# A graph attention layer on one core: prologue and first boundary in another order, and the residual added by transfers

## The chip, the cores and the metric

The kernel runs on one core of one Trainium2 chip. Five engines with queues of their own share the work: TensorE (PE) multiplies, VectorE (DVE) and ScalarE (ACT) work element by element, GpSimd (POOL) helps and issues some of the transfers, SyncE (SP) issues the stream of the adjacency matrix. They wait for each other through semaphores. The metric is the device time of one execution in microseconds (us).

## What is computed

```python
h = jnp.maximum(_layernorm(x, axis=-1), 0.0)          # x: 4096 x 128, float32
h = h @ W                                             # 128 x 128
s1 = h @ a1;  s2 = h @ a2
e = leaky_relu(s1[:, None] + s2[None, :], 0.2)
scores = where(adj > 0, e, -9e15)                     # adj: 4096 x 4096, int32
h_prime = softmax(scores, axis=1) @ h
out = x + elu(h_prime)
```

(The two layers of the reference stand under one name here; the layer norm has no learned scale.)

## The kernel before

**Tiling.** The 4096 nodes are 32 blocks of 128. The output nodes are taken in S = 4 super-tiles of ST = 8 blocks (1024 nodes); each super-tile goes over all T = 32 blocks of neighbours. For one block VectorE makes weights (`weights`, L809): the larger of a row factor and a column factor, times the adjacency, for 128 neighbours by 1024 output nodes. The last block of a super-tile is made in two halves (L802, L805). PE multiplies them with `gs`, the features times a column factor, which is kept as a high and a low 16-bit part: per block and bank of PSUM one product of 258 columns (L435) and one of 129 (L438), eight banks in all. Weights lie in a ring of WR = 8 buffers; the adjacency blocks, 512 KB each, come through a ring of R = 16 slots. SyncE asks for a block when VectorE's weights and ScalarE's bit test of the slot's old block are done.

**Prologue.** Eight groups of four blocks of x are normalised (`normalise`, VectorE L722 and GpSimd L316), turned on PE (`turn`, L362), rectified on ScalarE (`rectify`, L530, into yT), multiplied with W (L401, group number g) and read back (`read_h`, L537). A running minimum of s2 over the first groups is needed for the column factors: VectorE reduces it (`low`, L774), PE turns it behind group LOW_AT = 4 (L414), VectorE reduces again (L779) to `bias_v`. The row factors of super-tile 0 are turned on PE and copied from PSUM to `cp` by VectorE (`c_copy`, twice 512 columns, L729). `g_high` (ScalarE, L547) makes the high part of g for a block, `g_low` (VectorE, L816) the low part. `mean_rows` needs a product on PE (L457), a copy on ScalarE (L600) and a correction on VectorE (L835). The row factors of the other super-tiles go through a scratch tensor in memory and are broadcast into `cp` by GpSimd's queue (L324).

**Super-tile 0** makes its g on the way: ScalarE a high part per block ahead of time, VectorE `weights` and `g_low` in turn. PE takes blocks 0 to 3 in the banks that are free first (EARLY_BANKS), then the mean, then the other banks, where it waits for the mean's correction, then block by block in pairs. The last LAST0 = 2 blocks are taken in quarters of two banks, so that the first banks are finished sooner.

**Boundaries.** When super-tile s is done, ScalarE copies the high sums to `acc` (`copy_high`, L613, two halves, behind the bit test of jb = COPY_AT = 5, that is the third one), VectorE adds the low sums (`add_low`, L847, two halves, behind block ADD_AT = 2) and takes the reciprocal. PE may start the first four banks of s + 1 after the first addition and the others after the second. Later in s + 1 ScalarE applies exp and relu (L626, L628, behind jb = 9 to 15), VectorE combines them to `en` behind block OUT_AT = 20 (L861), GpSimd adds x (L329) and writes 512 KB of output (L332). The last super-tile has an ending of its own in quarters (L660, L883 to L900). The queues keep the order in which the code is written, so whatever stands behind a waiting instruction of an engine waits too. What GpSimd does for the super-tiles:

```python
with pool.Fori(0, S - 1) as s:
    pool.wait_ge(elu_ready, s + 1)
    nc.gpsimd.tensor_tensor(res[:, :, :], en[:, :, :], xs[:, bass.ds(s * ST, ST), :], ALU.add).then_inc(en_free, 1)
    pool.wait_ge(en_free, s + 1)
    pool.dma_start(out_v[:, bass.ds((s + 1) * ST - ST, ST), :], res[:, :, :]).then_inc(out_done, 16)
    pool.wait_ge(out_done, s * 16 + 16)
```

Of the kernel before, what the change touches and what calls it, by code (L numbers as in the profile page):

```python
# [21 lines left out]
def gat_kernel(nc: bass.Bass, x: bass.AP, adj: bass.AP, adjT: bass.AP, W: bass.AP, wT: bass.AP, a: bass.AP,  # L22
# [42 lines left out]
    GB0 = 4  # L65
    LOW_AT = 4
    LAST = 4
    LAST0 = 2
    WARM = 30
# [3 lines left out]

    COPY_AT, ELU_AT, ADD_AT, OUT_AT = 5, (9, 11, 13, 15), 2, 20
    TINY = 2.0 ** -76
# [13 lines left out]
    with ctx:  # L89
# [3 lines left out]
        def sem(name):  # L93
            return ctx.enter_context(nc.semaphore(name))
# [106 lines left out]
        c_turned = sem("c_turned")  # L201
        c_copied = sem("c_copied")
        rows_turned = sem("rows_turned")
# [16 lines left out]
        elu_ready = sem("elu_ready")  # L220
        en_free = sem("en_free")
        acc_free = sem("acc_free")
# [74 lines left out]
        def _(pool):  # L297
# [27 lines left out]

            with pool.Fori(0, S - 1) as s:

                pool.wait_ge(elu_ready, s + 1)
                nc.gpsimd.tensor_tensor(res[:, :, :], en[:, :, :], xs[:, bass.ds(s * ST, ST), :],  # L329
                                        ALU.add).then_inc(en_free, 1)  # L330
                pool.wait_ge(en_free, s + 1)
                pool.dma_start(out_v[:, bass.ds((s + 1) * ST - ST, ST), :], res[:, :, :]).then_inc(out_done, 16)  # L332

                pool.wait_ge(out_done, s * 16 + 16)
# [18 lines left out]
        def _(pe):  # L353
# [36 lines left out]
            for g in range(G):  # L390
                if g + 1 < G:
                    turn(g + 1)

                pe.wait_ge(yT_ready, g + 1)

                if g >= 2:
                    pe.wait_ge(h_act, g - 1)
                if g == LOW_AT + 2:
                    pe.wait_ge(bias_ready, 1)
                for k in range(GT):  # L400
                    last = nc.tensor.matmul(ps[:, 2 + 2 * (g % 2) + k // 2, (k % 2) * HC:(k % 2 + 1) * HC],  # L401
                                            yT[:, g % 2, k * P:(k + 1) * P], ww[:, :], start=True, stop=True)
                last.then_inc(h_mm, 1)
                if g == 1:
                    keep_warm(WARM_TURN[2])
                if g == 2:

                    pe.wait_ge(cq_ready, 1)
                    c_wide(0)
                    c_wide(1)  # L410
                if g == LOW_AT:

                    pe.wait_ge(low_ready, 1)
                    nc.tensor.transpose(ps[:, 3 + 2 * (LOW_AT % 2), 512 - P:512], low[:, :].to_broadcast([P, P]),  # L414
                                        ident[:, :]).then_inc(low_turned, 1)
# [33 lines left out]

            pe.wait_ge(c_copied, 2)  # L450
            pe.wait_ge(yT_ready, G)
# [14 lines left out]
            for jb in range(GB0, T - LAST0, GB):  # L466
                for half in range(2):
                    for k in range(GB):
                        products(0, True, jb + k, range(half * HB, (half + 1) * HB), half == 1)
# [40 lines left out]
        def _(act):  # L510
# [38 lines left out]
            def test_bits(s, pair, first):  # L549
# [3 lines left out]
                if not (first and pair < 2):  # L553
# [20 lines left out]
            deviations(5)  # L574
            rectify(4)
            rectify(5)
            read_h(3)
            rectify(6)
            rectify(7)

            act.wait_ge(bias_ready, 1)
            nc.scalar.activation(vf[:, 0:RUN_GROUPS * GT], hs[:, 0:RUN_GROUPS * GT, NS2], ACT.Exp, bias=bias_v[:, :],
                                 scale=-1.0).then_inc(v_ready, 1)
            act.wait_ge(consts_ready, 1)
            g_high(0)
            read_h(4)
            g_high(1)
# [15 lines left out]
            for t in range(GB0 + 1, AHEAD):  # L603
                g_high(t)
# [48 lines left out]
            act.wait_ge(acc_free, S)  # L653
            act.wait_ge(en_free, S - 1)
            for k in range(4 + 1):
# [26 lines left out]
        def _(dve):  # L682
# [42 lines left out]

            def c_copy(n):

                dve.wait_ge(c_turned, n + 1)
                nc.vector.tensor_copy(cp[:, n * SH:(n + 1) * SH], ps[:, 6 + n, :]).then_inc(c_copied, 1)  # L729

            def split(n, b):
# [47 lines left out]
            step(nc.vector.tensor_reduce(runmin[:, :], ps[:, 3 + 2 * (LOW_AT % 2), 512 - P:512], AX.X, ALU.min))  # L779
            nc.vector.tensor_scalar(bias_v[:, :], runmin[:, :], LOGSCALE, None, ALU.add).then_inc(bias_ready, 1)  # L780

            def weights(s, jb, first):
                if first and jb == 0:
                    dve.wait_ge(c_copied, 2)
                if first and jb == WR - 3:
# [27 lines left out]
            def g_low(t):  # L813
# [4 lines left out]

            weights(0, 0, True)
            weights(0, 1, True)  # L820
            g_low(0)
            g_low(1)

            weights(0, 2, True)
# [5 lines left out]
            weights(0, 3, True)  # L830
            g_low(3)
            split(2, slice(ST, T))

            dve.wait_ge(mean_hi, 1)
            nc.vector.scalar_tensor_tensor(mean_rows[64:P, 0:F], ps[64:P, 4, 0:F], MEAN, mean_rows[64:P, 0:F],  # L835
                                           ALU.mult, ALU.subtract).then_inc(mean_ready, 1)
            for jb in range(GB0, T):
                weights(0, jb, True)
                g_low(jb)

# [7 lines left out]

            with dve.Fori(1, S) as s:
                for jb in range(T):  # L850
                    weights(s, jb, False)
                    if jb == ADD_AT:
                        add_low(s - 1)
                    if jb == ADD_AT + 1:

                        dve.wait_ge(acc_ready, s * 2)
                        nc.vector.reciprocal(rt[:, :], acc[:, :, F]).then_inc(rt_ready, 1)
                    if jb == OUT_AT:
# [129 lines left out]
```

## Time and profile before

| | |
|---|---|
| median of 3 runs | 214.35 us (214.3 to 215.94) |
| profiled execution | 214.69 us, span from first to last instruction 213.0 us |
| PE busy | 197.0 us, 92% of the span |
| DVE busy | 199.1 us, 93% |
| ACT busy | 168.1 us, 79% |
| POOL busy | 24.3 us, 11% |
| DMA | 73.25 MB, 344 GB/s over the span |

PE's busy time counts pipelined products with modelled ends, so a full PE row says that it was not kept waiting, not that it could not go faster. Both PE and VectorE are above 90% over the span; which of them is waited for has to be read stage by stage: from the idle time ahead of an instruction and what ended it, and from the distance between the same instructions of successive super-tiles. The clock granted to TensorE was 0.997 of full speed in the mean, that is its upper level.

### The profile page before, as it was taken

The page shows a single profiled execution, that of the slowest core. Times are in us where ns is not written, and L with a number is a line of the kernel's source. Part 1 is how long each engine was busy: PE and PEld are TensorE (multiplying, and loading weights), DVE is VectorE, ACT ScalarE, POOL GpSimd, SP SyncE. Part 2 cuts the span into 40 slices and gives each one's busy share as a digit, 9 for nine tenths or more (in the row PEclk, how much of TensorE's full clock was granted, in tenths as well). Part 3 has the DMA queues.
Part 4 walks back from the last instruction along what each step waited for, and adds up shares of the span by engine and source line. Part 5 has one row for each costly group of instructions (what it writes and reads, how often), then busy time and mean ns, then how long its engine had stood idle before and what let it go on. Part 6 is the DMA issues. An engine that isn't in the chain of part 4 may idle for free.

```text
span 213.0 us, 5922 instructions
## 1 busy us (share of the span) xinstructions
PE 197.0 (92%) x2251; PEld 178.7 (84%) x2251; DVE 199.1 (93%) x302; ACT 168.1 (79%) x272; POOL 24.3 (11%) x44
## 2 busy tenths in 40 slices
PE   6879699999999879999999999999999999999980
PEld 6769597888888769999999899998998999989970
DVE  1888879999999999999999899999999999999994
ACT  2266769999999999999961699999904999994051
POOL 1585011000000000003200000005000000050023
PEclk9999999999999999999999999999999999999998
DMA  5999955999999999999999999999999999702002
GB/s 153 362 416 417 421 237 198 371 415 422 417 418 418 414 423 415 418 418 417 416 418 420 416 420 417 412 418 356 380 404 421 408 390 391 300 5 93 0 0 100
DMA packets 20497, 73.25 MB, mean 344 GB/s; under 512 B 2420, under 2 KB 2688, under 8 KB 20352
## 3 DMA queue, kind: packets, MB, share of 16 engines
q1 hardware_dynamic: 19440, 69.74, 81.9%
q0 software_dynamic: 608, 3.16, 3.9%
q8 instruction: 10, 0.16, 0.3%
q10 hardware_dynamic: 432, 0.13, 0.3%
q14 instruction: 7, 0.06, 0.1%
HBM read 70.91 MB, written 2.11 MB: 343 GB/s over the span
## 4 chain that ended last, share of the span: by engine, by line
PE 45%; DVE 32%; issue 15%; DMA 3%; POOL 2%; ACT 1%; DVEq 1%; SPq 0%; POOLq 0%
PE ps L435 26%; DVE w L809 22%; PE ps L438 13%; PE ps L401 3%; DMA xs<-in_x 3%; DVE gs L816 3%; POOL w L316 1%; PE ps L362 1%; DVE en L861 1%; DVE w L802 1%; DVE w L805 1%; DVE res L892 1%; ACT w L530 1%; DVE acc L883 1%; DVE acc L847 1%
## 5 line engine op out<-in xcount | busy, mean ns | idle before, releaser
L435 PE MATMUL ps<-gs,w 128*128 128x258 f16 x1024 | 175.0, 273 | 4.0 <-DVE acc L847 2.3
L438 PE MATMUL ps<-gs,w 128*128 128x129 f16 x1024 | 173.6, 220 | 0.0
L809 DVE SCALAR_TENSOR_TENSOR w<-cp,cqp,ring 128x1024 f32<-128x1024 int32 (+1 forms) x124 | 158.1, 1328 | 0.8 <-DVE en L861 0.5
L557 ACT ACTIVATE junk<-ring 128x2048 bf16<-128x2048 int32 x64 | 121.3, 1895 | 1.7 <-issue 1.7
L435 PEld LDWEIGHTS ps<-gs,w 128*128 128x128 f16 x1024 | 99.9, 98 | 20.5 <-DVE gs L816 4.4
L438 PEld LDWEIGHTS ps<-gs,w 128*128 128x128 f16 x1024 | 100.0, 98 | 0.5
L329 POOL TENSOR_TENSOR res<-en,xs 128x1024 f32<-128x1024 f32 x3 | 7.1, 2364 | 145.9 <-DVEq L864 145.9
L613 ACT COPY acc<-ps 128x516 f32<-128x516 f32 x6 | 3.4, 583 | 14.5 <-PE ps L438 14.5
L557 ACT ACTIVATION_READ_ACCUMULATOR junk<-ring (+1 forms) x64 | 11.9, 186 | 0.0
L816 DVE SCALAR_TENSOR_TENSOR gs<-hs,vf,gs 128x129 f16<-128x129 f32 x32 | 11.0, 344 | 0.9 <-ACT gs L547 0.9
L698 DVE BATCH_NORM_STATS2 bst<-xs 128x6 f32<-128x128 f32 x32 | 6.9, 276 | 5.1 <-DMA xs<-in_x 4.9
L547 ACT ACTIVATE gs<-hs,vf 128x129 f16<-128x129 f32 x32 | 11.2, 392 | 0.1
L401 PE MATMUL ps<-ww,w 128*128 128x130 f32 x64 | 8.5, 279 | 2.5 <-issue 2.0
L316 POOL TENSOR_SCALAR w<-xs,rstd,shift 128x128 f32<-128x128 f32 x22 | 10.0, 468 | 7.2 <-DVE shift L711 7.0
L401 PEld LDWEIGHTS ps<-ww,w 128*128 128x128 f32 x64 | 7.7, 191 | 3.1 <-issue 2.2
L660 ACT COPY acc<-ps 128x258 f32<-128x258 f32 x4 | 1.5, 375 | 10.3 <-PE ps L438 10.3
L530 ACT ACTIVATE w<-ps 128x512 f32<-128x512 f32 x8 | 4.7, 593 | 3.7 <-PE ps L362 3.7
L626 ACT ACTIVATE en<-acc,rt 128x128 f32<-128x128 f32 x24 | 7.6, 386 | 0.0
L628 ACT ACTIVATE acc<-acc,rt 128x128 f32<-128x128 f32 x24 | 7.6, 386 | 0.0
L374 PE MATMUL ps<-ident 128*128 128x128 f32 x30 | 6.0, 391 | 1.7 <-POOL ident L300 1.7
L374 PEld LDWEIGHTS ps<-ident 128*128 128x128 f32 x30 | 5.7, 213 | 1.7 <-POOL ident L300 1.7
L437 PE MATMUL ps<-mean_rows,tiny 128*128 128x129 f16 x32 | 7.0, 218 | 0.0
(80 smaller groups left out, 77.0 us busy)
## 6 DMA issues: line engine op xcount, KB each, us to landing
ring<-in_adjT SPq DMA_DIRECT2D x128, 512.0 KB, 8.3
xs<-in_x SPq DMA_DIRECT2D x3, 512.0 KB, 6.8
cp<-c_scratch POOLq DMA_DIRECT2D x1, 1536.0 KB, 9.3
out<-res POOLq DMA_DIRECT2D x3, 512.0 KB, 4.8
xs<-in_x SPq DMA_DIRECT2D x2, 256.0 KB, 3.8
out<-res SPq DMA_DIRECT2D x2, 256.0 KB, 2.0
wT_sb<-in_wT ACTq DMA_DIRECT2D x1, 64.0 KB, 4.5
ww<-in_W ACTq DMA_DIRECT2D x1, 64.0 KB, 6.2
```

The costliest lines, as they stand in the source:

```text
L316: last = nc.gpsimd.tensor_scalar(xn[:, g % XN, k, :], xs[:, t, :], rstd[:, t:t + 1], shift[:, t:t + 1], ALU.mult, ALU.add)
L329: nc.gpsimd.tensor_tensor(res[:, :, :], en[:, :, :], xs[:, bass.ds(s * ST, ST), :], ALU.add).then_inc(en_free, 1)
L374: nc.tensor.transpose(ps[:, 7, 0:P], ident[:, :], ident[:, :])
L401: last = nc.tensor.matmul(ps[:, 2 + 2 * (g % 2) + k // 2, (k % 2) * HC:(k % 2 + 1) * HC], yT[:, g % 2, k * P:(k + 1) * P], ww[:, :], start ...
L435: nc.tensor.matmul(ps[:, i, 0:2 * D], hi, gs[:, jb, :], start=(jb == 0), stop=False)
L438: last = nc.tensor.matmul(ps[:, i, 0:D], lo, gs[:, jb, 0:D], start=False, stop=(jb == T - 1))
L547: nc.scalar.activation(gs[:, t, 0:D], hs[:, t, H0:HW], ACT.Copy, scale=vf[:, t:t + 1]).then_inc(g_hi, 1)
L557: nc.scalar.activation(junk[:, pair % 2, :, :], ring[:, k:k + 2, :], ACT.Square, bias=-0.5, accum_out=bits[:, bass.ds(s * (T // 2) + pair, ...
L626: last = nc.scalar.activation(en[:, b, :], acc[:, b, 0:F], ACT.Exp, scale=rt[:, b:b + 1])
L628: last = nc.scalar.activation(acc[:, b, 0:F], acc[:, b, 0:F], ACT.Relu, scale=rt[:, b:b + 1])
L809: nc.vector.scalar_tensor_tensor(w[:, jb % WR, :], cp[:, bass.ds(s * SC, SC)], cqp[:, jb, 1:2], ring[:, jb % R, :], ALU.max, ALU.mult).the ...
L816: nc.vector.scalar_tensor_tensor(gs[:, t, D:2 * D], hs[:, t, H0:HW], vf[:, t:t + 1], gs[:, t, 0:D], ALU.mult, ALU.subtract).then_inc(g_lo, 1)
```

## The change

Prologue: the minimum is turned behind group 3 instead of 4, in a part of bank 7 of PSUM that one copy of the row factors has just left; one of the two copies of row factors goes from VectorE to ScalarE; VectorE normalises the last group behind its copy; a third block of weights stands ahead of the first low part of g, and from then on the low part stands ahead of its block's weights; the mean's correction stands behind blocks 4 and 5. ScalarE's order of rectify, read and g changes with it. PE no longer waits for the bias.

First boundary: only the last block of super-tile 0 is taken in quarters; ScalarE's copies stand behind the first bit test, at all boundaries; VectorE's additions stand behind block 1 at the first boundary and behind block 2 at the others. Super-tile 1 is written out on VectorE and no longer part of its loop.

Output: GpSimd's queue copies the x of super-tiles 0 to 2 from memory to the output in memory, right behind the broadcast of the row factors; later the three `en` are added to it by transfers that accumulate. GpSimd's three additions and the buffer between fall away.

```diff
-    LOW_AT = 4
+    LOW_AT = 3
-    LAST0 = 2
+    LAST0 = 1
-    COPY_AT, ELU_AT, ADD_AT, OUT_AT = 5, (9, 11, 13, 15), 2, 20
+    COPY_AT, ELU_AT, ADD_AT, OUT_AT = 1, (9, 11, 13, 15), (2, 1, 2, 2), 20
...
-            with pool.Fori(0, S - 1) as s:
+            pool.dma_start(out_v[:, 0:(S - 1) * ST, :], x_v[:, 0:(S - 1) * ST, :]).then_inc(x_out, 16)
+            pool.wait_ge(x_out, 16)
+            for s in range(S - 1):
 
                 pool.wait_ge(elu_ready, s + 1)
-                nc.gpsimd.tensor_tensor(res[:, :, :], en[:, :, :], xs[:, bass.ds(s * ST, ST), :],
-                                        ALU.add).then_inc(en_free, 1)
-                pool.wait_ge(en_free, s + 1)
-                pool.dma_start(out_v[:, bass.ds((s + 1) * ST - ST, ST), :], res[:, :, :]).then_inc(out_done, 16)
+                pool.dma_start(out_v[:, s * ST:(s + 1) * ST, :], en[:, :, :], accum_op=ALU.add).then_inc(out_done, 16)
...
-                if g == LOW_AT + 2:
-                    pe.wait_ge(bias_ready, 1)
...
                 if g == LOW_AT:
 
                     pe.wait_ge(low_ready, 1)
-                    nc.tensor.transpose(ps[:, 3 + 2 * (LOW_AT % 2), 512 - P:512], low[:, :].to_broadcast([P, P]),
+                    pe.wait_ge(c_dve, 1)
+                    nc.tensor.transpose(ps[:, 7, 0:P], low[:, :].to_broadcast([P, P]),
                                         ident[:, :]).then_inc(low_turned, 1)
...
             rectify(4)
+            act.wait_ge(c_turned, 1)
+            nc.scalar.copy(cp[:, 0:SH], ps[:, 6, :]).then_inc(c_act, 1)
             rectify(5)
             read_h(3)
-            rectify(6)
-            rectify(7)
 
             act.wait_ge(bias_ready, 1)
...
+            rectify(6)
+            read_h(4)
             act.wait_ge(consts_ready, 1)
             g_high(0)
-            read_h(4)
+            rectify(7)
             g_high(1)
...
             g_high(4)
+            g_high(5)
 
             act.wait_ge(mean_mm, 1)
...
                 if part == 0:
 
                     act.wait_ge(rt_ready, s + 1)
-                    act.wait_ge(en_free, s)
+                    act.wait_ge(out_done, s * 16)
...
-            normalise(G - 1)
             dve.wait_ge(h_act, RUN_GROUPS)
             nc.vector.tensor_reduce(low[:, :], hs[:, 0:RUN_GROUPS * GT, NS2], AX.X, ALU.min).then_inc(low_ready, 1)
-            c_copy(0)
-            c_copy(1)
+            dve.wait_ge(c_turned, 2)
+            nc.vector.tensor_copy(cp[:, SH:SC], ps[:, 7, :]).then_inc(c_dve, 1)
+            normalise(G - 1)
...
-            with dve.Fori(1, S) as s:
+            def super_tile(s, add_at):
+
                 for jb in range(T):
                     weights(s, jb, False)
-                    if jb == ADD_AT:
+                    if jb == add_at:
                         add_low(s - 1)
...
+            super_tile(1, ADD_AT[1])
+            with dve.Fori(2, S) as s:
+                super_tile(s, ADD_AT[2])
```

Of the order in which VectorE's instructions stand, two places follow. The first is the start of the weights, from the normalising of the last groups to block 3 (w are weights, gs low parts, cp row factors). Before:

```order
L722 TENSOR_SCALAR w<-xs,mv,rstd 128x128 x3
L774 TENSOR_REDUCE low<-hs 128x1
L729 COPY cp<-ps 128x512 x2
L779 TENSOR_REDUCE runmin<-ps 128x1
L780 TENSOR_SCALAR bias_v<-runmin 128x1
L809 SCALAR_TENSOR_TENSOR w<-cp,cqp,ring 128x1024 x2
L816 SCALAR_TENSOR_TENSOR gs<-hs,vf,gs 128x129 x2
L809 SCALAR_TENSOR_TENSOR w<-cp,cqp,ring 128x1024
L816 SCALAR_TENSOR_TENSOR gs<-hs,vf,gs 128x129
```

In the change:

```order
L771 TENSOR_REDUCE low<-hs 128x1
L773 COPY cp<-ps 128x512
L725 TENSOR_SCALAR w<-xs,mv,rstd 128x128 x3
L777 TENSOR_REDUCE runmin<-ps 128x1
L778 TENSOR_SCALAR bias_v<-runmin 128x1
L808 SCALAR_TENSOR_TENSOR w<-cp,cqp,ring 128x1024 x3
L815 SCALAR_TENSOR_TENSOR gs<-hs,vf,gs 128x129 x2
L808 SCALAR_TENSOR_TENSOR w<-cp,cqp,ring 128x1024
L815 SCALAR_TENSOR_TENSOR gs<-hs,vf,gs 128x129
```

The three normalising instructions (of two groups before, those behind the last shift) have gone behind the minimum and the copy, one copy is gone, and three blocks instead of two stand ahead of the first low part. The second place is VectorE around the mean's correction (mean_rows). Before:

```order
L816 SCALAR_TENSOR_TENSOR gs<-hs,vf,gs 128x129
L734 TENSOR_SCALAR cqp<-cqf 128x48
L737 SCALAR_TENSOR_TENSOR cqp<-cqf,cqp 128x48
L835 SCALAR_TENSOR_TENSOR mean_rows<-ps,mean_rows 64x128
L809 SCALAR_TENSOR_TENSOR w<-cp,cqp,ring 128x1024
L816 SCALAR_TENSOR_TENSOR gs<-hs,vf,gs 128x129
```

In the change:

```order
L815 SCALAR_TENSOR_TENSOR gs<-hs,vf,gs 128x129
L808 SCALAR_TENSOR_TENSOR w<-cp,cqp,ring 128x1024
L815 SCALAR_TENSOR_TENSOR gs<-hs,vf,gs 128x129
L732 TENSOR_SCALAR cqp<-cqf 128x48
L735 SCALAR_TENSOR_TENSOR cqp<-cqf,cqp 128x48
L815 SCALAR_TENSOR_TENSOR gs<-hs,vf,gs 128x129
L808 SCALAR_TENSOR_TENSOR w<-cp,cqp,ring 128x1024
L839 SCALAR_TENSOR_TENSOR mean_rows<-ps,mean_rows 64x128
L815 SCALAR_TENSOR_TENSOR gs<-hs,vf,gs 128x129
```

Two more blocks, 4 and 5, with their low parts stand ahead of the correction. On ScalarE the two copies of the sums (acc) at the first boundary moved as this piece of the difference shows (ISA and REGISTER_ALU rows are the loop's counters):

```order
+L557 ISA
+L557 ACTIVATE junk,bits<-ring 128x2048
+L614 ISA
+L616 COPY acc<-ps 128x516
+L614 REGISTER_ALU
+L616 COPY acc<-ps 128x516
```

They stand behind the first bit test of a super-tile now, where there were three.

## Rows read from the trace of the kernel before

**Rows 1.** PE timeline at the borders of the super-tiles: start, duration, engine, line, operation, [idle before]

```profile
73.91 0.22 PE L438 MATMUL ps<-gs,w 128*128 128x129 f16 x1
76.01 0.28 PE L435 MATMUL ps<-gs,w 128*128 128x258 f16 x1 [1.88 <-DVE acc L847]
...
119.34 0.28 PE L435 MATMUL ps<-gs,w 128*128 128x258 f16 x1
...
163.54 0.28 PE L435 MATMUL ps<-gs,w 128*128 128x258 f16 x1 [0.38 <-DVE acc L847]
...
206.77 0.22 PE L438 MATMUL ps<-gs,w 128*128 128x129 f16 x1
```

**Rows 2.** busy us (and count) per engine, super-tile 1: PE, PEld, DVE, ACT, POOL; clock, DMA

```profile
76.00:119.30 43.30, 43.29 (x520) 39.87 (x520) 42.97 (x37) 34.81 (x49) 2.94 (x2) 1.00 1.03 418
```

**Rows 3.** waits of 31 to 71 us: who waited for whom, total, times, longest

```profile
PEld ps L435 <- DVE gs L816: 3.9, 12, 0.5
```

**Rows 4.** VectorE timeline, prologue

```profile
18.32 0.85 DVE L722 TENSOR_SCALAR w<-xs,mv,rstd 128x128 f32<-128x128 f32 x3
...
19.18 1.28 DVE L729 COPY cp<-ps 128x512 f32<-128x512 f32 x2
20.91 0.29 DVE L779 TENSOR_REDUCE runmin<-ps 128x1 f32<-128x128 f32 x1 [0.46 <-PE ps L414]
...
21.34 2.48 DVE L809 SCALAR_TENSOR_TENSOR w<-cp,cqp,ring 128x1024 f32<-128x1024 f32 x2
...
30.48 1.28 DVE L809 SCALAR_TENSOR_TENSOR w<-cp,cqp,ring 128x1024 f32<-128x1024 f32 x1
```

**Rows 5.** VectorE timeline, first boundary

```profile
71.48 3.67 DVE L809 SCALAR_TENSOR_TENSOR w<-cp,cqp,ring 128x1024 f32<-128x1024 int32 x3
75.18 1.29 DVE L847 TENSOR_TENSOR acc<-acc,ps 128x516 f32<-128x516 f32 x2
```

**Rows 6.** ScalarE timeline, first boundary

```profile
74.08 1.04 ACT L613 COPY acc<-ps 128x516 f32<-128x516 f32 x2
```

**Rows 7.** PE timeline, fourth group of the prologue

```profile
18.38 1.06 PE L401 MATMUL ps<-ww,w 128*128 128x130 f32 x8
```

**Rows 8.** ScalarE timeline, prologue and first bit tests

```profile
19.91 0.60 ACT L530 ACTIVATE w<-ps 128x512 f32<-128x512 f32 x1 [0.64 <-PE ps L362]
...
29.84 0.28 ACT L600 ACTIVATE mean_rows<-ps 128x128 f16<-128x128 f32 x1 [1.58 <-PE ps L457]
...
31.35 1.89 ACT L557 ACTIVATE junk<-ring 128x2048 bf16<-128x2048 int32 x1
...
33.83 1.89 ACT L557 ACTIVATE junk<-ring 128x2048 bf16<-128x2048 int32 x1
```

**Rows 9.** waits of the whole span, VectorE's in the prologue

```profile
DVE mean_rows L835 <- ACT mean_rows L600: 1.2, 1, 1.2
...
DVE gs L816 <- ACT gs L547: 0.9, 2, 0.4
```

**Rows 10.** VectorE and GpSimd timelines beside GpSimd's first addition

```profile
99.44 3.49 DVE L809 SCALAR_TENSOR_TENSOR w<-cp,cqp,ring 128x1024 f32<-128x1024 int32 x1 [0.24 <-DVE en L861]
...
99.48 2.37 POOL L329 TENSOR_TENSOR res<-en,xs 128x1024 f32<-128x1024 f32 x1 [65.23 <-DVEq L864]
```

**Rows 11.** ScalarE and VectorE timelines, first sums of the last super-tile

```profile
203.09 0.38 ACT L660 COPY acc<-ps 128x258 f32<-128x258 f32 x1 [8.75 <-PE ps L438]
...
204.04 0.41 DVE L883 TENSOR_TENSOR acc<-acc,ps 128x258 f32<-128x258 f32 x1
```

**Rows 12.** DMA, 62 to 68 us: queue, packets, MB, share of engines; issues, us to landing

```profile
q1 hardware_dynamic: 677, 2.48, 101.4%
...
ring<-in_adjT SPq DMA_DIRECT2D x5, 512.0 KB, 10.3
```

**Rows 13.** DMA issues of the whole span, us to landing

```profile
cp<-c_scratch POOLq DMA_DIRECT2D x1, 1536.0 KB, 9.3
```

**Rows 14.** DMA, 38 to 44 us, GpSimd's queue

```profile
q0 software_dynamic: 111, 1.17, 50.1%
```

More of the change, by code:

```diff
@@ L201, in gat_kernel @@
         c_turned = sem("c_turned")
-        c_copied = sem("c_copied")
+        c_act = sem("c_act")
+        c_dve = sem("c_dve")
         rows_turned = sem("rows_turned")
@@ L220, in gat_kernel @@
         elu_ready = sem("elu_ready")
-        en_free = sem("en_free")
+        x_out = sem("x_out")
         acc_free = sem("acc_free")
@@ L448, in quarters @@
                         products(s, first, jb, range(quarter * QB, (quarter + 1) * QB), quarter == 3)
-            pe.wait_ge(c_copied, 2)
+            pe.wait_ge(c_act, 1)
+            pe.wait_ge(c_dve, 1)
             pe.wait_ge(yT_ready, G)
@@ L467, in _ @@
                 for half in range(2):
-                    for k in range(GB):
+                    for k in range(min(GB, T - LAST0 - jb)):
                         products(0, True, jb + k, range(half * HB, (half + 1) * HB), half == 1)
@@ L602, in _ @@
             nc.scalar.copy(c_rows, ps[0:T - ST, 5, 0:P]).then_inc(rows_ready, 1)
-            for t in range(GB0 + 1, AHEAD):
+            for t in range(GB0 + 2, AHEAD):
                 g_high(t)
@@ L653, in _ @@
             act.wait_ge(acc_free, S)
-            act.wait_ge(en_free, S - 1)
+            act.wait_ge(out_done, 16 * (S - 1))
             for k in range(4 + 1):
@@ L724, in normalise @@
                 last.then_inc(xn_dve, 1)
-            def c_copy(n):
-                dve.wait_ge(c_turned, n + 1)
-                nc.vector.tensor_copy(cp[:, n * SH:(n + 1) * SH], ps[:, 6 + n, :]).then_inc(c_copied, 1)
             def split(n, b):
@@ L771, in _ @@
             shifts(5)
-            normalise(G - 1)
             dve.wait_ge(h_act, RUN_GROUPS)
             nc.vector.tensor_reduce(low[:, :], hs[:, 0:RUN_GROUPS * GT, NS2], AX.X, ALU.min).then_inc(low_ready, 1)
-            c_copy(0)
-            c_copy(1)
+            dve.wait_ge(c_turned, 2)
+            nc.vector.tensor_copy(cp[:, SH:SC], ps[:, 7, :]).then_inc(c_dve, 1)
+            normalise(G - 1)
             dve.wait_ge(low_turned, 1)
-            step(nc.vector.tensor_reduce(runmin[:, :], ps[:, 3 + 2 * (LOW_AT % 2), 512 - P:512], AX.X, ALU.min))
+            step(nc.vector.tensor_reduce(runmin[:, :], ps[:, 7, 0:P], AX.X, ALU.min))
             nc.vector.tensor_scalar(bias_v[:, :], runmin[:, :], LOGSCALE, None, ALU.add).then_inc(bias_ready, 1)
@@ L783, in weights @@
                 if first and jb == 0:
-                    dve.wait_ge(c_copied, 2)
+                    dve.wait_ge(c_act, 1)
+                    dve.wait_ge(c_dve, 1)
                 if first and jb == WR - 3:
@@ L820, in _ @@
             weights(0, 1, True)
+            weights(0, 2, True)
             g_low(0)
             g_low(1)
-            weights(0, 2, True)
+            weights(0, 3, True)
             g_low(2)
@@ L829, in _ @@
             nc.vector.tensor_copy(square[:, :], ysum[:, G:G + 1].to_broadcast([P, P])).then_inc(ysum_ready, 1)
-            weights(0, 3, True)
             g_low(3)
+            weights(0, 4, True)
+            g_low(4)
             split(2, slice(ST, T))
[L834 to L837, printed above, removed]
+            for jb in range(GB0 + 1, T):
+                g_low(jb)
                 weights(0, jb, True)
-                g_low(jb)
+                if jb == GB0 + 1:
+                    dve.wait_ge(mean_hi, 1)
+                    nc.vector.scalar_tensor_tensor(mean_rows[64:P, 0:F], ps[64:P, 4, 0:F], MEAN, mean_rows[64:P, 0:F],
+                                                   ALU.mult, ALU.subtract).then_inc(mean_ready, 1)
             def add_low(s):
@@ L847, in add_low @@
                     nc.vector.tensor_tensor(acc[:, b, :], acc[:, b, :], ps[:, b, D:2 * D], ALU.add).then_inc(acc_ready, 1)
-            with dve.Fori(1, S) as s:
+            def super_tile(s, add_at):
                 for jb in range(T):
                     weights(s, jb, False)
-                    if jb == ADD_AT:
+                    if jb == add_at:
                         add_low(s - 1)
-                    if jb == ADD_AT + 1:
+                    if jb == add_at + 1:
                         dve.wait_ge(acc_ready, s * 2)
```

## Prediction, made before the change was run

> **What bounds the kernel now.** The PE timeline, read at the borders of the super-tiles, comes first [rows 1]. The last product of super-tile 0 starts at 73.91, the first of super-tile 1 at 76.01 after an idle 1.88 put down to VectorE's addition, the first of super-tile 2 at 119.34, of super-tile 3 at 163.54, and the last product of all at 206.77. Super-tile 1 takes 43.33 us from start to start, and the busy times of that stretch show PE busy for 43.29 of 43.30 us [rows 2]: here PE sets the pace. VectorE is busy for 42.97 there, with hardly any slack, but it is not what is waited for. Super-tile 2 takes 44.20, with an idle 0.38 ahead of the next one [rows 1].
>
> So four kinds of time are to be had: the prologue ahead of the first products, super-tile 0, the first boundary, and what the three super-tiles behind it lose against 43.33. In super-tile 0 the list of waits has PE's weight loads waiting 12 times, 3.9 us in all, for VectorE's low halves of g [rows 3]. VectorE goes from block 4 at 30.48 [rows 4] to the end of block 31 at 71.48 [rows 5], 28 blocks at 1.464 us; PE needs 43.33 / 32 = 1.354 for one. Until 71.48 the kernel therefore runs at VectorE's pace, and what VectorE saves ahead of that moves the boundary. At the boundary VectorE makes three blocks of weights (3.67 us, 1.22 each) and only then adds the low halves, at 75.18 [rows 5]; the first addition frees PE at 76.01. ScalarE's copies are at 74.08, ahead of it [rows 6].
>
> **The change, part by part.** *Start of the weights.* Before, VectorE spends 0.85 on three normalising instructions from 18.32, takes a minimum, makes two PSUM copies (1.28), waits 0.46, reduces at 20.91 and starts weights at 21.34 [rows 4]. The wait is for PE's transpose of the minimum, which stands behind the fifth group. Afterwards the order is minimum, one copy (0.64), the normalising three, reduction: 18.32 + 0.1 + 0.64 + 0.85 = 19.9. The transpose now stands behind the fourth group, whose matmuls start at 18.38 and take 1.06 [rows 7]; with VectorE's copy, for which it also waits now, done at 19.06, its result is there near 19.7. VectorE waits for nothing and starts the weights 1.0 earlier, at 20.3; bounds 0.6 (the copy alone) and 1.1 (copy and wait). Queued behind the waiting transpose on PE are the later turns and groups; they move by its own length, some 0.2. The copy that VectorE gives away goes to ScalarE ahead of a rectify that starts at 19.91 after an idle 0.64 [rows 8]; two copies of this width take 1.04 there [rows 6], so one fits. Without that gap it would delay the first g by 0.5.
>
> *Behind it.* From 21.34 to 30.48 VectorE makes four blocks and four low halves and waits 0.9 in two places for ScalarE's g and 1.2 for the mean [rows 4, 9]. Afterwards a third block stands ahead of the first low half, and the mean's correction stands behind blocks 4 and 5 instead of ahead of 4. The first cover is that block, 1.2, against two waits of 0.9 together; the second is two blocks with their low halves, 2.9 against 1.2. ScalarE is no later: its wait for the mean ended at 29.84 [rows 8], behind products that need block 3, which comes some 2 earlier now; PE's first sixteen products then bind, and the mean comes near 28.9. Both waits go: 2.0, bounds 0.9 (the mean is still waited for) and 2.1. VectorE's end of super-tile 0 moves from 71.48 to 71.48 - 1.0 - 2.0 = 68.5. PE waits for the correction ahead of its last eight early products; it comes near 30.4, about as before, and PE has block 4 from 31.8 on: 28 blocks at 1.354 end at 69.7.
>
> *First boundary.* Two blocks instead of three stand ahead of the addition: 68.5 + 2.4 = 70.9, the first addition 0.65, its release 0.13: PE restarts near 71.6 instead of 76.01. That is 4.4. ScalarE's first copy must be done by 70.9. Its first bit test moves from 31.35 to about 30.1 (the mean 1.0 earlier, one g less behind it). Twelve tests with two g's each, 2.48 apart, and four bare ones at 1.89 [rows 8] end super-tile 0 at 67.4, and the first test of super-tile 1 ends at 69.3. PE's first half is done near 69.0, since only the last block is now split into quarters; the copy is done by 69.9. There is 1.0 to spare, and past that each us of ScalarE is one of PE. Moving the copies from behind three tests to behind one makes this possible; at the later boundaries ScalarE stands waiting for PE already. The quarter split itself is priced at nothing: it brings PE's end forward where PE then waits for the addition anyway.
>
> *GpSimd's addition.* The weight instruction beside it took 3.49, while GpSimd's took 2.37 [rows 10]: 2.3 of VectorE over its 1.22, three times. The Trainium skill (SBUF — State Buffer, section Who interferes with whom) says that a VectorE instruction with two SBUF inputs and a GpSimd one that reads SBUF shut each other out for a whole instruction; by that rule, the trace agrees. I book much less than three times 2.3, since PE paces these stretches: from 76.01 to 206.77 is 130.76, three super-tiles at 43.33 less 0.11 for the last product are 129.88, and all stalls together are 0.88. I take 0.7, bounds 0 and 0.9. At the very end VectorE is late as well: ScalarE's first copy of the last super-tile ends at 203.47 and VectorE's addition to it starts at 204.04 [rows 11]. With 2.3 more in hand its closing sums lie ahead of the copy: 0.4, bounds 0 and 0.57.
>
> *The transfers.* Three plain writes go; three that also read their target come. Nobody needs them soon, since the buffer en is written again 30 us later. The price on the adjacency stream lies between nothing and one more 512 KB each, with most of 16 blocks in hand: nothing. The copy of x (1536 KB, memory to memory) is another matter. It stands on GpSimd's queue right behind the broadcast of c, where the adjacency stream has just restarted and then fills the engines to 101.4% as late as 62 to 68 [rows 12], so a hold-up there is not caught up before the boundary. Ring slots of super-tile 0 are freed by ScalarE's tests: blocks 32 and 33 are asked for when the ninth ends, 30.1 + 9 x 2.48 = 52.4, and wanted at 67.4 by the test, 68.5 by the weights. That is 15.0; landing takes 10.3 there [rows 12]. So 4.7 more are free, and 1.0 on top before PE notices. The nearest row is the broadcast, of the same size on the same queue: 9.3 to land [rows 13], and by the queue's row 1.17 MB took 50.1% of the engines for 6 us [rows 14], that is 4.0 for all 1.57 MB. Lower bound 4.0, nothing lost; upper bound 9.3 with the stream held throughout, 3.6 lost. I take a value nearer the lower, since the row shows the stream getting the other half: 6, which loses 0.3; with a weight or two late, 0.4.
>
> The Trainium skill (DMA: Bandwidth & Descriptors, section Latency and other measured facts) gives some 207 GB/s in each direction for copies from memory to memory; an estimate from that page is 7.6 us here, 1.9 lost, and the sum would be 211.1. No row here shows such a copy.
>
> **Sum.** 4.4 - 0.4 + 0.7 + 0.4 = 5.1. The profiled execution took 214.69 (span 213.0 and 1.7 around it); 214.69 - 5.1 = 209.6. The median of the runs is 214.35, 0.34 lower, so 209.6 leans to the high side by as much.
>
> **Rivals.** *The copy of x holds the adjacency*, and the boundary waits for blocks 32 and 33. For it: the stream is full, so nothing is caught up. Against it: 5.7 us of room. At 7 to 9.3 us of copy the loss is 1.3 to 3.6 instead of 0.4: 210.5 to 212.8, middle 211.6. Chance 0.20. The figure of the Trainium skill above speaks for it.
>
> *PE becomes the bound of super-tile 0.* The mean's correction now queues behind two more blocks, and PE's block 4 behind it. For it: 69.7 is already behind VectorE's 68.5. Against it: PE's first half has 1.4 of room before the addition. If all 3.9 of the waits [rows 3] came back, PE would end at 73.6, its first half 0.7 earlier, and restart 1.3 behind that, at 74.2: 2.6 less gain, 212.2; with half of them 0.6 less, 210.2. Chance 0.09.
>
> *Slower.* The copy again, at a rate that stops the stream, which nothing in this trace does. Without it the gain is 5.5, and 5.7 of hold-up are free, so it decides at 11.2 us of stopped stream; from 13.3 on the kernel is slower by over 1%, 216.5, three times what the broadcast took of the engines. Against it speaks that very row. Chance 0.05.
>
> *VectorE was the bound after all.* Then 6.8 instead of 0.7 come back, and the time is 203.5. PE's 43.29 of 43.30 [rows 2] is against it. Chance 0.02.
>
> **How the numbers follow.** The forecast with small deviations, 208.2 to 210.6, has 0.64. The range 208.2 to 212.2 leaves out the 0.02 below, the slower case and the upper parts of the two middle rivals, about 0.08; 0.85 lies inside. A measurement of this kernel can tell about 1% from no change. Faster by over 1% (below 212.2): 0.64 + 0.02 + 0.15 + 0.05 = 0.86; I put 0.84, for costs that no row shows. Within 1%: 0.11. Slower: 0.05.
>
> **What would show it.** Weights start at 20.3, blocks of super-tile 0 end near 68.5, PE restarts near 72.0 and starts its last product near 202.1; no weight instruction lasts over 1.4 us; the last super-tile's first addition follows its copy at once. The idle time ahead of super-tile 1 names an addition if I am right, a transfer or ScalarE if the copy of x holds the ring; landing times between 50 and 62 then exceed 16. The forecast is wrong if PE still shows waits of 3 us or more in super-tile 0, or if VectorE stands idle there for more than a few tenths.

## Result and the profile after

The changed kernel takes 208.5 us (median of 4 runs, 208.2 to 208.66), the kernel before, run beside it, 214.32 (214.28 to 215.94): a ratio of 0.971, with an interval of 0.966 to 0.976. Measured again, it takes 208.55 (208.34 to 208.7), a ratio of 0.969 (0.962 to 0.975). The 70 timed runs of the kernel before fall into a lower group, 40 at 213.8 to 214.6, and an upper group, 30 at 215.5 to 216.3, and gains are counted from the middle of the lower one, 214.3: 5.8 us.

The page of the changed kernel, engines and chain, against the table of before, and then the chain of the kernel before:

```profile
PE 195.0 (94%) x2251; PEld 179.0 (86%) x2251; DVE 191.8 (93%) x301; ACT 169.5 (82%) x273; POOL 18.7 (9%) x42
...
PE 66%; DVE 12%; DMA 9%; ACT 6%; issue 3%; POOL 2%; SPq 0%; DVEq 0%; POOLq 0%
```

```profile
PE 45%; DVE 32%; issue 15%; DMA 3%; POOL 2%; ACT 1%; DVEq 1%; SPq 0%; POOLq 0%
```

VectorE is busy for 7.3 us less, GpSimd for 5.6 less. In the chain, the work that ended last followed back, VectorE's share falls from 32 to 12%. The 9% of DMA are no time lost: for the most part they are the transfer of block 32, from 51.41 to 64.59, and the weights of that block start only at 67.81. The PE timeline of the changed kernel at the borders, columns as in [rows 1]:

```profile
69.81 0.22 PE L437 MATMUL ps<-gs,w 128*128 128x129 f16 x1
71.15 0.28 PE L434 MATMUL ps<-gs,w 128*128 128x258 f16 x1 [1.12 <-DVE acc L848]
...
201.04 0.22 PE L437 MATMUL ps<-gs,w 128*128 128x129 f16 x1
```

The restart has moved from 76.01 to 71.15, still named by VectorE's addition, and from there to the last product are 129.89 us, which is three times 43.33 less 0.10: the later borders have no idle time left. The busy times of the three later super-tiles (columns as in [rows 2], with their window's length ahead of PE) say the same of VectorE, which now has 1.3 to 2.5 us to spare in each:

```profile
71.10:114.40 43.30, 43.25 (x521) 40.02 (x522) 42.01 (x38) 35.91 (x49) 0.91 (x1) 1.00 1.03 405
114.40:157.80 43.40, 43.33 (x523) 39.89 (x521) 41.08 (x37) 36.50 (x50) 0.87 (x1) 1.00 1.03 406
157.80:201.20 43.40, 43.33 (x523) 39.82 (x520) 40.90 (x55) 37.34 (x57) 2.44 (x3) 1.00 0.76 298
```

VectorE's timeline, at the places of [rows 4, 5, 10]:

```profile
19.41 0.28 DVE L777 TENSOR_REDUCE runmin<-ps 128x1 f32<-128x128 f32 x1
...
19.84 3.68 DVE L808 SCALAR_TENSOR_TENSOR w<-cp,cqp,ring 128x1024 f32<-128x1024 f32 x3
...
29.40 0.29 DVE L839 SCALAR_TENSOR_TENSOR mean_rows<-ps,mean_rows 64x128 f16<-64x128 f32 x1
...
67.81 2.48 DVE L808 SCALAR_TENSOR_TENSOR w<-cp,cqp,ring 128x1024 f32<-128x1024 f32 x2
70.32 1.29 DVE L848 TENSOR_TENSOR acc<-acc,ps 128x516 f32<-128x516 f32 x2
...
95.75 12.05 DVE L808 SCALAR_TENSOR_TENSOR w<-cp,cqp,ring 128x1024 f32<-128x1024 f32 x10 [0.21 <-DVE en L863]
```

No wait stands ahead of the minimum's reduction, the mean's correction or the addition, and ten weight instructions behind the one that makes `en` take 12.05 together, none of them 3.49. The waits of 31 to 71 us, where [rows 3] had 3.9 us of PE's loads waiting for low parts of g, and ScalarE's timeline at the boundary [rows 6]:

```profile
PEld ps L434 <- issue: 1.1, 4, 0.3
ACT acc L616 <- PE ps L437: 0.9, 1, 0.9
```

```profile
66.55 1.89 ACT L557 ACTIVATE junk<-ring 128x2048 bf16<-128x2048 int32 x1
...
69.40 1.25 ACT L616 COPY acc<-ps 128x516 f32<-128x516 f32 x2 [0.86 <-PE ps L437]
```

No engine is named any more that PE waits for between 31 and 71 us (for the 1.1 on "issue" the profile shows no cause); ScalarE waits for PE at the boundary. The transfers of 62 to 68 us and, of the whole span, GpSimd's, as in [rows 12, 13]:

```profile
q1 hardware_dynamic: 671, 2.44, 100.8%
...
ring<-in_adjT SPq DMA_DIRECT2D x4, 512.0 KB, 15.4
```

```profile
cp<-c_scratch POOLq DMA_DIRECT2D x1, 1536.0 KB, 9.4
out<-in_x POOLq DMA_DIRECT2D x1, 1536.0 KB, 14.5
out<-en POOLq DMA_DIRECT2D x3, 512.0 KB, 8.5
```

A block of the adjacency that is asked for in this window lands 15.4 us later, where it was 10.3. That is the copy of x, as the kernel without it shows below. ScalarE notices it: in super-tiles 1 to 3 its bit tests stand waiting for 11.2 us in all, where it was 1.7 in the kernel before and nothing in the kernel without a copy. Each test that waits starts 0.16 to 0.25 us after its second block has landed. The waits of 71 to 201 us:

```profile
ACT junk L557 <- issue: 10.0, 7, 3.2
...
ACT junk L557 <- DMA ring<-in_adjT: 1.2, 2, 0.6
```

It costs nothing, since ScalarE still waits for PE at each later boundary.

### The profile page after: what moved, and what is told of

Its sections match the earlier page's. It is cut to its first block, busy times and chain, and to the rows that moved or that the text cites. A ratio compares the mean times of both kernels' runs of the same rounds, so it can differ in the third digit from the quotient of the medians.

```text
span 206.9 us, 5892 instructions
## 1 busy us (share of the span) xinstructions
PE 195.0 (94%) x2251; PEld 179.0 (86%) x2251; DVE 191.8 (93%) x301; ACT 169.5 (82%) x273; POOL 18.7 (9%) x42
## 4 chain that ended last, share of the span: by engine, by line
PE 66%; DVE 12%; DMA 9%; ACT 6%; issue 3%; POOL 2%; SPq 0%; DVEq 0%; POOLq 0%
PE ps L434 40%; PE ps L437 21%; DMA ring<-in_adjT 6%; DVE w L808 6%; PE ps L399 3%; ACT junk L557 3%; DMA xs<-in_x 3%; DVE gs L815 2%; POOL w L317 1%; ACT gs L547 1%; PE ps L362 1%; DVE acc L848 1%; ACT w L530 1%; PE ps L436 1%; DVE res L898 1%
## 5 line engine op out<-in xcount | busy, mean ns | idle before, releaser
L808 DVE SCALAR_TENSOR_TENSOR w<-cp,cqp,ring 128x1024 f32<-128x1024 f32 (+1 forms) x124 | 151.5, 1275 | 0.7 <-PE ps L437 0.5
L332 POOL DMA_DIRECT2D out<-en x3 | 2.6, 879 | 147.4 <-DVEq L866 147.4
L547 ACT ACTIVATE gs<-hs,vf 128x129 f16<-128x129 f32 x32 | 11.2, 392 | 0.0
L848 DVE TENSOR_TENSOR acc<-acc,ps 128x516 f32<-128x516 f32 x6 | 4.1, 689 | 3.9 <-ACT acc L616 3.8
## 6 DMA issues: line engine op xcount, KB each, us to landing
out<-in_x POOLq DMA_DIRECT2D x1, 1536.0 KB, 14.5
```

The costliest lines, as they stand in the source:

```text
L547: nc.scalar.activation(gs[:, t, 0:D], hs[:, t, H0:HW], ACT.Copy, scale=vf[:, t:t + 1]).then_inc(g_hi, 1)
L808: nc.vector.scalar_tensor_tensor(w[:, jb % WR, :], cp[:, bass.ds(s * SC, SC)], cqp[:, jb, 1:2], ring[:, jb % R, :], ALU.max, ALU.mult).the ...
```

## Experiments

**The change in three parts.** The first kernel has the output's part alone (the copy of x and the accumulating transfers), the second everything but that, the third the prologue's order alone, the fourth the first boundary's alone. Argument lists are shortened to "...", and the semaphores and loops that go with these lines are left out.

```diff
 e1_output: kernel before, and
-  nc.gpsimd.tensor_tensor(res, en, xs ...)
-  pool.dma_start(out_v[...], res)
+  pool.dma_start(out_v[...], x_v[...])
+  pool.dma_start(out_v[...], en, accum_op=ALU.add)
 e2_order: changed kernel, and these four lines the other way round
 e3_prologue: e2_order, and
-  LAST0 = 1;  COPY_AT = 1;  ADD_AT = (2, 1, 2, 2)
+  LAST0 = 2;  COPY_AT = 5;  ADD_AT = (2, 2, 2, 2)
 e4_boundary: kernel before, and
-  LAST0 = 2;  COPY_AT = 5;  ADD_AT = 2
+  LAST0 = 1;  COPY_AT = 1;  ADD_AT = (2, 1, 2, 2)
```

> The kernel before with the output part of the change alone: x copied in memory, three accumulating transfers, no addition on GpSimd. Theory (PE paces super-tiles 1 to 3): the stretch from PE's first to its last product of these super-tiles shrinks by its stalls alone, 130.76 to about 130.0, and the ending by 0.4; in all 1.1 faster than before, 213.2. Rival (VectorE was the bound): three times 2.3, about 207.5. Rival (the copy of x holds the adjacency): slower than 214.3.

> The change without its output part: GpSimd adds and writes as before. Theory: the first boundary is as early as in the change (PE restarts near 71.2), the stalls and the ending (0.9 and 0.4) are not gained: 209.8. Rival (the copy of x costs 0.4 or more at the boundary): PE restarts earlier than in the change, and landing times of the adjacency fall back to 10. Rival (VectorE is the bound): about 214.

> The prologue part alone: three blocks ahead of the addition, copies of the sums behind the third bit test, last two blocks in quarters, GpSimd adds. VectorE ends super-tile 0 by 3.3 earlier. Theory: ScalarE's copy, behind three tests, is then what the boundary waits for (test ends near 72.2, copy 72.8, addition 73.5): PE restarts only 2.0 to 2.4 earlier than before, 212.0 to 212.4. Rival (the boundary follows VectorE alone): 3.3 earlier, 211.0.

> The boundary part alone: copies behind the first bit test, first addition behind block 1, one block in quarters, prologue and output as before. Theory: one block of weights less ahead of the addition, 1.2 faster, 213.1; with the prologue alone that is 3.2 to 3.6 in all where both together give 4.5, since each uncovers the wait that the other removes. Rival (the parts simply add up): 4.5 less what the prologue alone gives, 1.2 to 2.5.

Medians: 214.44 (213.03 to 215.43), 210.55 (210.32 to 210.68), 213.97 (212.34 to 215.16) and 214.12 (213.51 to 215.48), beside 214.62 for the kernel before (25 runs, 12 of them in the upper group). By the medians the three single parts gain 0.2, 0.7 and 0.5, with intervals of the ratio that reach 1.000, 0.999 and 1.000: their times alone hardly tell them from no change. Three of the four spread over 2 to 3 us, so fastest is compared with fastest (213.97 for the kernel before): 0.9, 3.7, 1.6 and 0.5 us of gain. The three single parts together make 3.0, where the whole change makes 5.6 in this way of counting (208.34 against 213.94 in the second measurement).

Only the first came as expected, and only in its fastest run, which is the one traced: from its first product of super-tile 1 to the last of all are 129.89 us there. The second was expected at 209.8, the third at 212.0 to 212.4, which only its fastest run reaches, the fourth at 213.1. The parts need each other, in two ways that the traces show. The first is in the third kernel: VectorE ends super-tile 0 at 67.7 but waits 1.33 us for ScalarE's copies, which still stand behind the third bit test, and PE is idle for 3.61 us. The second is in the second kernel (and the same in the fourth): PE's borders, and VectorE and GpSimd beside the first addition, by their timelines:

```profile
71.06 0.28 PE L435 MATMUL ps<-gs,w 128*128 128x258 f16 x1 [1.12 <-DVE acc L849]
...
115.48 0.28 PE L435 MATMUL ps<-gs,w 128*128 128x258 f16 x1 [0.42 <-DVE acc L849]
...
159.28 0.28 PE L435 MATMUL ps<-gs,w 128*128 128x258 f16 x1 [0.38 <-DVE acc L849]
...
202.51 0.22 PE L438 MATMUL ps<-gs,w 128*128 128x129 f16 x1
```

```profile
95.66 5.80 DVE L809 SCALAR_TENSOR_TENSOR w<-cp,cqp,ring 128x1024 f32<-128x1024 f32 x3 [0.21 <-DVE en L864]
```

```profile
95.74 3.45 POOL L330 TENSOR_TENSOR res<-en,xs 128x1024 f32<-128x1024 f32 x1 [63.50 <-DVEq L867]
```

Three weight instructions take 5.80 instead of 3.67 beside GpSimd's addition. Super-tile 1 now lasts 44.42 and super-tile 2 43.80; before they were 43.33 and 44.20. From the restart to the last product 1.57 us are lost, where the kernel before loses 0.88; the 0.7 between them is what the second and the fourth kernel miss of their expected gains. The likely reason, not tested by itself: PE restarts behind two blocks instead of three, so VectorE enters super-tile 1 with one block less in hand, and the 2.1 us beside GpSimd, which the old boundary hid in super-tile 1, come out there. With the earlier boundary GpSimd's addition costs more, and taking it out is worth 2.05 behind it (210.55 to 208.5), not 0.9.

**The copy of x.** The changed kernel again, with the copy only when super-tile 0 is done; with the copy made twice, the second time into a spare tensor; and with no copy and plain writes (the residual of super-tiles 0 to 2 is left out there).

```diff
 e5_copy_late
+  pool.wait_ge(acc_done, 4)
   pool.dma_start(out_v[...], x_v[...]).then_inc(x_out, 16)
 e6_copy_twice
   pool.dma_start(out_v[...], x_v[...]).then_inc(x_out, 16)
+  pool.dma_start(spare[...], x_v[...]).then_inc(x_out, 16)
 e7_plain
-  pool.dma_start(out_v[...], x_v[...]).then_inc(x_out, 16)
-  pool.dma_start(out_v[...], en, accum_op=ALU.add)
+  pool.dma_start(out_v[...], en)
```

> The copy of x is issued only when super-tile 0 is done on PE (near 70) instead of behind the broadcast near 33. Theory (the copy costs nothing where it stands, since the landing time of 15 just fits the 14.7 or so of room): same time, 208.5, with landing times near 10 between 50 and 68. Forecast's term (copy costs 0.4 at the boundary): 0.4 faster. Rival (in super-tile 1 the copy is worse): slower.

> The copy of x is made twice, the second time to memory that nobody reads, right behind the first. Theory (one copy took about 4.3 of all engines and left about 1.4 of room at the boundary): landing rises to 19 or 20, ScalarE's first test of super-tile 1 starts near 70, PE restarts 2 to 3 later, 210.5 to 211.5. Rival (the copy only takes idle turns of the engines): same time.

> No copy of x, and plain writes of en in place of accumulating ones: the residual of super-tiles 0 to 2 is left out. Theory (copy and accumulation are hidden): same time within 0.3, 208.2 to 208.6. Forecast's terms: 0.4 faster. Rival (the accumulating transfers slow the adjacency in super-tiles 1 to 3): over 1 faster.

Medians: 208.58, 212.44 and 208.43, beside 208.55 for the changed kernel. The copy, where it stands, and the accumulation cost nothing that can be measured. Yet one copy holds the stream up. Blocks asked for at 62 to 68 land in 15.4 us with it and in 10.5 in the kernel without it; with the copy made late, blocks asked for at 50 to 68 land in 9.9. A second copy costs 3.9, more than the 2 to 3 that were expected, and at another place than the boundary. The waits of that kernel's 45 to 66 us say where:

```profile
DVE w L810 <- DMA ring<-in_adjT: 3.4, 2, 2.4
PE ps L436 <- DVE w L810: 3.3, 3, 2.3
```

VectorE stands still in the middle of super-tile 0, for block 19 and again for block 20. Block 19 is therefore the place to measure the room. Its landing time, and VectorE's row for its weights, in the kernel without a copy (asked for at 34.68), with one copy (34.46) and with two (34.42):

```profile
ring<-in_adjT SPq DMA_DIRECT2D x1, 512.0 KB, 9.9
...
ring<-in_adjT SPq DMA_DIRECT2D x1, 512.0 KB, 13.6
...
ring<-in_adjT SPq DMA_DIRECT2D x1, 512.0 KB, 17.0
```

```profile
49.19 1.27 DVE L806 SCALAR_TENSOR_TENSOR w<-cp,cqp,ring 128x1024 f32<-128x1024 f32 x1
...
48.97 1.28 DVE L808 SCALAR_TENSOR_TENSOR w<-cp,cqp,ring 128x1024 f32<-128x1024 f32 x1
...
51.42 1.28 DVE L810 SCALAR_TENSOR_TENSOR w<-cp,cqp,ring 128x1024 f32<-128x1024 f32 x1 [2.41 <-DMA ring<-in_adjT]
```

Without a copy the block lands 4.6 us ahead of its weights (34.68 + 9.9 = 44.6 against 49.19). One copy takes 3.7 of that (13.6 - 9.9) and leaves 0.9; two would take 7.1, which is 2.5 too many. So the room is real and nearly used up: one copy fits, a second behind it does not.

**Where the two groups come from.** The third kernel's trace shows the clock fall: products behind its idle time start at 0.27 and 0.22 each and then take 0.42 and 0.32.

```profile
73.53 0.28 PE L435 MATMUL ps<-gs,w 128*128 128x258 f16 x1 [3.61 <-DVE acc L849]
...
74.06 0.42 PE L435 MATMUL ps<-gs,w 128*128 128x258 f16 x1
74.27 0.32 PE L438 MATMUL ps<-gs,w 128*128 128x129 f16 x1
```

```profile
74.00:76.00 2.00, 2.00 (x16) 1.61 (x14) 2.00 (x3) 2.00 (x3) 0.00 (x0) 0.50 1.02 418
```

The granted clock there is 0.50, the lower level of 1.2 GHz. The theory was that the kernel before loses its upper group's 1.6 us in the same way, behind the 1.88 of [rows 1]. Two kernels fill the idle time of the boundary with small products, one in the kernel before, one in the third; two more runs are the kernel before for its trace.

```diff
 e9_fill_before (n = 24, kernel before), e10_fill_prologue (n = 44, e3_prologue)
   for quarter in range(4):
+      for _ in range(n if first and quarter == 3 else 0):
+          nc.tensor.matmul(ps[:, 7, 384:512], tiny, tiny, start=False, stop=False)
```

> The kernel before with 24 small products (128 columns each, into a spare part of bank 7) on TensorE between the third and the last quarter of super-tile 0, so that the idle time ahead of super-tile 1 shrinks from 1.88 to about 0.6 us. The restart should stay near 76.0, since VectorE's addition sets it. Theory: the upper group of times of the kernel before (about 215.9, clock .987 to .990) comes from a clock that falls after that idle time; then the upper group is gone, all runs lie between 213.9 and 214.7 and the granted clock is at .994 or more. Rival: the upper group has another cause, such as a clock that falls elsewhere in the span; then about half of the runs stay at 215.5 to 216.3.

> The prologue's part alone, with 44 such products at the same place, against its idle time of 3.61 us. Theory: all runs come near its fastest time, 212.0 to 212.6, with products of 0.27 and 0.22 behind the restart and a clock of .993 or more. Rival, another cause: the times spread from 212.3 to 215.2 as without the filling. If the fill delays the last sums by more than ScalarE's copies leave room for, all runs are equally later by a few tenths.

> The kernel before once more, for its trace. Theory: if this execution is one of the upper group (an even chance), then the products behind the restart near 76 take 0.42 and 0.32 instead of 0.27 and 0.22 for some 3 us, and about 1.6 us is lost there and nowhere else. Rival: the products there stay at 0.27 and 0.22 and the loss lies elsewhere.

> As the run ahead of it, a second trace of the kernel before, since each execution falls into the lower or the upper group by chance.

The theory fell for the kernel before and held for the third. Filled, the third kernel's six runs lie at 212.37 to 212.82. The filled kernel before stays at 215.65 (8 of 12 runs in the upper group), and its trace, of a run of 215.77, shows the clock at 0.50 not at the boundary but at 26 to 28 us. Both traces of the kernel before were of the upper group (215.70 and 216.31), and they show the fall at the same early place. The first of them, PE timeline and busy times:

```profile
24.20 3.01 PE L401 MATMUL ps<-ww,w 128*128 128x130 f32 x16 [2.00 <-issue]
27.01 0.42 PE L435 MATMUL ps<-gs,w 128*128 128x258 f16 x1
27.22 0.32 PE L438 MATMUL ps<-gs,w 128*128 128x129 f16 x1
...
28.55 0.27 PE L435 MATMUL ps<-gs,w 128*128 128x258 f16 x1
```

```profile
26.00:28.00 2.00, 2.00 (x13) 1.74 (x13) 1.97 (x5) 1.13 (x4) 0.00 (x0) 0.50 1.02 416
```

and VectorE's timeline behind it:

```profile
31.17 0.29 DVE L835 SCALAR_TENSOR_TENSOR mean_rows<-ps,mean_rows 64x128 f16<-64x128 f32 x1 [2.57 <-ACT mean_rows L600]
```

Ahead of the prologue's last two groups PE is idle for 2.00 us. In the trace that the prediction read, the same groups stand behind the same idle time and run at full clock:

```profile
24.79 2.02 PE L401 MATMUL ps<-ww,w 128*128 128x130 f32 x16 [2.00 <-issue]
```

At half clock they and the first products end later, so the mean does too, VectorE waits 2.57 for it instead of 1.2 [rows 9], and the whole kernel is that much later. The last run fills this idle time.

```diff
 e13_fill_group: kernel before, and
+  if g == LOW_AT + 2:
+      pe.wait_ge(c_copied, 2)
+      keep_warm(22)
   if g >= 2:
       pe.wait_ge(h_act, g - 1)
```

> The kernel before with 22 small products on TensorE ahead of the sixth and seventh group of the prologue, where it stands idle for 2.00 us until 24.79. They should end near 24.3 and delay nothing. Theory, after the two traces of the kernel before that show the clock at 0.50 around 26 to 28: that idle time lets the clock fall in part of the executions, and with it filled all runs lie between 213.8 and 214.6, at a granted clock of .994 or more. Rival: the clock falls there for another reason, and a part of the runs stays at 215.5 to 216.3.

All 12 runs lie at 213.76 to 214.47, while 9 of 17 of the kernel before beside them are in the upper group. (Their granted clock is 0.991 to 0.998, where 0.994 or more was expected.) So the upper group is the fall of the clock behind that idle time: filling it takes the group away, and the three traces of the upper group all show the fall. The traces of the first and the fourth kernel (213.03 and 213.51) have the same 2.00 us ahead of the same groups and, like the trace that the prediction read, no fall. Why it falls in some executions only stays open, and so does what spreads the upper half of the first kernel's runs (granted clock 0.984 to 0.985), for which there is no trace. In the changed kernel ScalarE reads a group's result back ahead of g's high part, one group runs earlier and the idle time is 0.74:

```profile
22.38 1.06 PE L399 MATMUL ps<-ww,w 128*128 128x130 f32 x8
24.18 1.13 PE L399 MATMUL ps<-ww,w 128*128 128x130 f32 x8 [0.74 <-ACT hs L537]
```

## What of the prediction held, and which step failed

The direction and the mechanism of the gain held. The step that failed is the cost of the copy of x: a loss of 0.4 was booked, and there is none. The gain is 5.8 from the lower group instead of 5.1, and the measured 208.5 lies near the low end of the range 208.2 to 212.2, 1.1 below the forecast 209.6.

*Boundary, 4.4.* Everything upstream of the change happens to be 0.37 earlier in the profiled execution of after (the fourth group of the prologue starts at 18.01, before at 18.38; among the traces with the old prologue order it starts anywhere from 17.47 to 18.40), so 0.37 is added here to its times. Weights start at 20.21 (forecast 20.3). VectorE ends super-tile 0 at 68.18 (68.5): neither g nor the mean is waited for. Two blocks and half an addition later PE restarts at 71.52, forecast 71.6 ahead of the copy's 0.4. So 4.49 came for 4.4. PE's own end of super-tile 0 was forecast at 69.7 and is 70.18. The room of 1.0 that ScalarE was given became about 0.3: its bit test ended 0.5 earlier than worked out (68.81 for 69.3), but PE's first half came 0.8 later (69.77 for 69.0), and the copy waited for that.

*The copy of x, 0.4: the step that failed.* The prediction set a hold-up of 6 (between 4.0 and 9.3) against a room of 4.7 + 1.0 at blocks 32 and 33. At block 33 the landing time is 14.0 with the copy and 9.9 without, so the hold-up is 4.1, not 6, and in the kernel without a copy the block lands 4.8 ahead of its bit test. It fits, and the loss is nothing: 208.55 with the copy, 208.43 without. The room was nearly right in size, although the 10.3 of landing in it is that of blocks asked for at 62 to 68; block 33 took 9.7 in the kernel before. But it was looked for at the wrong place. The tightest block is 19, with 4.6 of room and 0.9 left, and the doubled copy lost its time there, in super-tile 0, and not at the boundary. The Trainium skill (DMA: Bandwidth & Descriptors, section Latency and other measured facts) gives the 207 GB/s behind the estimate of 7.6 us for copies between tensors in memory at a row pitch of 512 KiB, on the queues of SyncE and ScalarE. This copy is neither (its rows stand 16 KiB apart, on the queue of GpSimd); it landed in 14.5 us, the hold-up seen is 3.7 to 4.9, and the measurement decides.

*Stalls, 0.7.* All 0.88 went. That the price depends on the boundary (1.57 with the new one) was not seen; it changes nothing in the sum of the whole, but would have misled anyone who made one part alone. The rule of the Trainium skill (SBUF — State Buffer, section Who interferes with whom) agrees with both ends: 5.80 for three weight instructions beside GpSimd's addition, 12.05 for ten without it.

*Ending, 0.4.* ScalarE's first copy of the last super-tile starts at 197.37 and VectorE's addition now waits for it, where before it came 0.57 behind the copy's end [rows 11]:

```profile
197.78 0.42 DVE L889 TENSOR_TENSOR acc<-acc,ps 128x258 f32<-128x258 f32 x1 [1.14 <-ACT acc L663]
```

From the last product to the end of the span are 5.86 us, where they were 6.23: 0.37.

*Sum.* 4.49 + 0.88 + 0.37 = 5.74, and 5.8 was measured. Of the 1.1 between 209.6 and 208.5, 0.4 is the copy, 0.3 the profiled execution's late start (the prediction named the 0.34 by which it is slower than the median and left it in), 0.2 the stalls, and 0.2 small deviations.

*Rivals.* The copy of x holding the adjacency did not come, but only 0.9 us were missing from it, at block 19. PE did become what paces super-tile 0, and it costs nothing, since VectorE's addition still comes 1.12 us of idle time later. VectorE as the bound is excluded: it is busy for only 40.9 to 42.0 us of each later super-tile now, and the three together still take 129.89, PE's three times 43.33 less 0.10.

*What the profile of one execution hid.* The forecast priced waits from an execution without the fall of the clock. That PE stands idle for 2.00 us ahead of the prologue's last groups was in that trace, and the prediction does not mention it. In 30 of 70 runs it costs 1.6 us through the clock (the share differs from one set of runs to the next, from 3 of 17 to 5 of 7), and the change takes it away as well: all 8 runs of the changed kernel lie at 208.2 to 208.7. So in the mean over all executions the change gains more than 5.8: some 6.5, an estimate by 30 / 70 of 1.6.

## What to carry to other kernels

Price a transfer beside a full stream by two numbers, the room between when a block is due to land and wanted, and the hold-up by the landing times; if the first is larger, the loss is nothing. Look for the room at every block behind the start of the transfer and not only at the next border: here the tightest block was 19, and the room had been worked out for 32 and 33. Parts that move one border have to be measured together: with the earlier restart here the next slow instruction cost more, and an earlier prologue was worth little until the copies moved too. Idle time of TensorE off the critical path is not free if the clock can fall behind it; compare the granted clock of several executions.

## What the runs showed of the hardware

Behind the same idle time of 2.00 us, with the same instructions around it, TensorE's granted clock falls to 0.50 in three traces and stays at 1.00 in three others. Behind 3.61 us it fell in the one trace taken, and the times of that kernel spread over 2.8 us until the idle time was filled. The idle time of 1.88 us at the boundary of the kernel before showed no fall in any of its three traces. A transfer that adds 512 KB into memory lands in 8.5 us and takes GpSimd 0.87 to issue; the plain write in its place, in the kernel without a copy, took 0.53 to issue and landed in 7.0. A copy of 1536 KB within memory beside the full stream of the adjacency held that stream up by 3.7 to 4.9 us.
